# A perceiver block on one core: the gate's logits from VectorE products and one matmul with ones, in place of four matmuls with the token's column

## The chip, the cores and the metric

The kernel runs on one core of one Trainium2 chip. The metric is the device time of one execution in microseconds (us); the number given for a kernel is the median of its runs.

## What is computed

The reference, cut to what matters. There are 16 batches (`B`), 128 tokens (`T`), width 512 (`D`), and a context of 2048 rows.

```python
x = x + xattn(layernorm(x), ctx)          # softmax(x @ ctx.T) @ ctx, per batch
x = x + attn(layernorm(x), ...)           # 16 heads of 32, rope, causal, output projection Wc
x = x + ffn(layernorm(x), Wr, A, Bw)

def ffn(x, Wr, A, Bw):                    # 8 experts (E), 2 chosen (K), rank 64 (R)
    gates = _gates(x[:, 0, :], Wr)        # from token 0 of the batch alone
    mid = einsum('blh,erh->belr', x, A)
    expert_out = einsum('belr,ehr->belh', mid, Bw)
    return x + einsum('be,belh->blh', gates, expert_out)

def _gates(cls_tok, Wr):
    logits = cls_tok @ Wr.T               # 8 logits, each a sum over 512 channels
    ...                                   # softmax over the two largest
```

## The kernel before

The five engines run in parallel, each through a fixed order of steps written out by hand. A step is a letter; `FIRST` and `ROUND` hold the letters of each engine, and `in_order` walks them: first the opening sequence, then the same round again and again. Engines meet only at counting semaphores; `go.wait_ge` leaves out a wait that the engine has already passed.

The context (64 MB) is read twice, once transposed for the scores and once straight for the values. Each batch has 16 pieces of 128x1024 fp32: pieces 0 to 7 for the scores, 8 to 15 for the values. A piece goes through a pipeline:

- SyncE (`piece`, L241) issues its DMA into one of 6 raw buffers. SyncE's queue is one line: what stands behind a waiting step waits as well.
- ScalarE (`high_part`, L469) makes its rounded high part, into one of 5 buffers.
- VectorE (`low_part`, L613) or GpSimd (`low_part`, L824) subtracts to get the low part. `LOW_BY` gives pieces 3, 7, 11 and 15 to GpSimd, the other twelve to VectorE.
- TensorE uses both parts: `score_piece` (L309, L310, L312) and `value_piece` (L335, L336, L338).

Work of three batches is interleaved in a round. While the feed-forward part of batch b is computed, TensorE projects batch b+1 for self attention (`project_in`, L282 to L284) and takes scores of batch b+2. I call the stretch from the gate of batch b to the gate of batch b+1 "round b".

The steps near the gate, in TensorE's order `...nfSgppSpmSrreSs`:

- `n`, `f`: transposes of the normed tokens of batch b+1 and of the third norm of batch b (L275). ScalarE copies the latter to SBUF as `ffn_tokensT` (`third_copy`, L570).
- `S`: a score piece. `g`: the gate (L437). `p`: projections. `m`: the first expert product (L445). `r`: transposes of roped q and k. `e`: the second expert product (L451), which waits for VectorE's `scale_middle` (L790).

VectorE's order there is `...nfLaLgirLMQLrLLMmv...`: `a` is `normed_low` (L691), `L` a low part, `g` the choice of the two largest logits (L771, L773, L774), `i` the two shares (L778 to L783, behind an exponential of ScalarE, L574), `r` the rope products (L702, L704), `M` a move of scores (L637), `m` is L790 and `v` is L711.

GpSimd adds up the rope parts (`rope_sum`, L840) and then takes the low part of score piece 7, in its order `...r1rLL...`.

SyncE's order is `PPPPOPPPPPxEPPPPPPP`. `E` (`experts`) waits for `picked`, the signal of the gate's choice, reads the two indices into registers and issues four DMAs (L254, L257). The `P` right behind it is piece 10 of batch b+2. On VectorE the low part of that piece is the third-last step before `m` (the second `L` of `rLLMm`).

Bank `bank_b[3]` holds in turn the transposes, the logits, the middle product and the expert output.

Of the kernel before, what the change touches and what calls it, by code (L numbers as in the profile page):

```python
# [7 lines left out]
ALU, ACT, AX = mybir.AluOpType, mybir.ActivationFunctionType, mybir.AxisListType  # L8

P = 128  # L10
# [3 lines left out]
E, R = 8, 64  # L14
KD = D // P
# [38 lines left out]
ROUND = {  # L54
    "pe": "eSsTTTVtVtVvTvtVVtvVQvVyVoSSSSnfSgppSpmSrr",
    "act": "TETxxHEmmxTxmHHTmHHQyHHHHnfHHHgrrHHvqkuHHEE",
    "dve": "NsTsTsLsLRhhcTchLThccLylLXoLMnfLaLgirLMQLrLLMmvezM",
    "pool": "LLvLL23r1r",
    "sp": "PPPPOPPPPPxEPPPPPPP",
}  # L60
# [4 lines left out]
def in_order(engine, steps):  # L65

    taken, skip = dict.fromkeys(steps, 0), dict(SKIP[engine])
    total = {letter: NB * ROUND[engine].count(letter) + ONCE.get(engine + letter, 0) for letter in steps}

    def take(letter):  # L70
        if taken[letter] < total[letter]:
            steps[letter](taken[letter])
            taken[letter] += 1

    for letter in FIRST[engine]:
        take(letter)
    while taken != total:
        for letter in ROUND[engine]:
            if skip.get(letter, 0):
                skip[letter] -= 1  # L80
            else:
                take(letter)
# [20 lines left out]
def perceiver(nc, x, ctxT, ctx, wdT, up, wc, expA, expB, const_t, ident_t, out):  # L103
    with ExitStack() as stack:
        def sb(name, shape, dt=F32):
            return stack.enter_context(nc.sbuf_tensor(name, shape, dt))

        def ps(name, shape, dt=F32):
            return stack.enter_context(nc.psum_tensor(name, shape, dt))

        def sem(name):
            return stack.enter_context(nc.semaphore(name))
# [16 lines left out]
        tT3 = sb("ffn_tokensT", [P, D])  # L129
# [18 lines left out]
        cosb, sinb, mask, slot, wr = (const[:, a:b] for a, b in zip(CONST_AT, CONST_AT[1:]))  # L148
# [11 lines left out]
        top = sb("gate_top", [P, 8])  # L160
        topi = sb("gate_index", [P, 8], U32)
        gt = sb("gate_scratch", [P, 8])

        bank_s = [ps(f"bank_scores{i}", [P, 512]) for i in range(2)]
        bank_o = ps("bank_cross_out", [P, 512])
# [3 lines left out]
        bank_b = [ps(f"bank_self{i}", [P, 512]) for i in range(4)]  # L169
# [4 lines left out]
        const_landed, ident_landed, up_landed = sem("constants_landed"), sem("identity_landed"), sem("up_landed")  # L174
# [7 lines left out]
        gate_logits, mids, ffn_raw, folded = sem("gate_logits"), sem("mids"), sem("ffn_raw"), sem("folded")  # L182
# [4 lines left out]
        third_copied, gate_exp, w_high = sem("third_copied"), sem("gate_exp"), sem("weights_high")  # L187
# [7 lines left out]
        v_rest, self_max, p_low = sem("v_rest"), sem("self_max"), sem("p_low")  # L195
        y_moved, y_ready = sem("y_moved"), sem("y_ready")
        attended, residual, picked, gate_diff = sem("attended"), sem("residual"), sem("picked"), sem("gate_diff")
        gates_ready = sem("gates_ready")
        mid_scaled, summed, w_low, powm_set = sem("mid_scaled"), sem("summed"), sem("weights_low"), sem("minus_half_set")
        mask_ready = sem("mask_ready")  # L200

# [2 lines left out]
        ones_set = sem("ones_set")  # L204

        def f32(ap):
            return ap.bitcast(F32)
# [62 lines left out]
        def tensor(eng):  # L270
            go = Once(eng)
# [160 lines left out]

            def gate(b):
                go.wait_ge(third_copied, b + 1)
                go.wait_ge(const_landed, 16)
                for c in range(KD):
                    last = eng.matmul(bank_b[3][:, 0:E], tT3[:, c * P:c * P + 1].to_broadcast([P, P]),  # L437
                                      wr[:, c * E:(c + 1) * E], start=c == 0, stop=c == KD - 1)
                last.then_inc(gate_logits, 1)

            def middle(b):
                go.wait_ge(experts_landed, 64 * (b + 1))
# [6 lines left out]
            def experts_out(b):  # L449
# [3 lines left out]
            in_order("pe", {"Q": query, "S": score_piece, "T": turn_prob, "V": value_piece, "W": fold,  # L453
                            "n": turn_normed, "p": project_in, "r": turn_roped, "s": self_scores, "t": turn_self,
                            "v": self_values, "y": turn_y, "o": project_out, "f": turn_third, "g": gate,
                            "m": middle, "e": experts_out})

# [128 lines left out]
        def vector(eng):  # L586
            go, steps = Once(eng), [0]
            part = lambda n: vp[:, :, n * DH:(n + 1) * DH]

            def step(instruction):  # L590
                instruction.then_inc(dve_step, 1)
                steps[0] += 1

            def last_step():
                go.wait_ge(dve_step, steps[0])
# [159 lines left out]
            def third_norm(b):  # L755
# [6 lines left out]
                go.wait_ge(normed_third, b + 1)  # L762
                eng.tensor_tensor(x1, x1, xn3[:, :], ALU.add).then_inc(residual, 1)

            def gate(b):
                logits = bank_b[3][:, 0:E]
                go.wait_ge(gate_logits, b + 1)
                if b:
                    go.wait_ge(experts_landed, 64 * b)
                    go.wait_ge(mid_scaled, b)  # L770
                step(eng.max(top[:, :], logits))  # L771
                last_step()
                eng.max_index(topi[:, :], top[:, :], logits).then_inc(picked, 1)  # L773
                eng.tensor_tensor(gt[:, 0:1], top[:, 1:2], top[:, 0:1], ALU.subtract).then_inc(gate_diff, 1)  # L774
# [17 lines left out]
            def sum_out(b):  # L792
# [10 lines left out]
                             "N": whole_max, "R": whole_sum, "T": prob_low, "X": cross_out, "n": second_norm,  # L803
                             "W": weight_low, "a": normed_low, "r": rope, "v": value_rest, "s": self_maxima,
                             "h": self_low, "c": combine, "y": y_low, "o": attend, "f": third_norm,
                             "g": gate, "i": gate_shares, "m": scale_middle, "e": sum_out})

        def gpsimd(eng):  # L810
            go = Once(eng)
            part = lambda n: vp[:, :, n * DH:(n + 1) * DH]

            def inverse_root(which, var, b, rstd):
                s = st[:, which, :]
                go.wait_ge(powm_set, 1)
                go.wait_ge(var, b + 1)
                eng.tensor_tensor(s[:, 11:12], s[:, 10:11], powm[:, :], ALU.pow).then_inc(rstd, 1)  # L818

            def low_part(k):  # L820
                full, i = divmod(k, LOW_BY.count("p"))
                n = full * NPB + [m for m in range(NPB) if LOW_BY[m] == "p"][i]
                go.wait_ge(ctx_high, n + 1)
                eng.tensor_tensor(lo[:, n % SPLIT, :], raw[:, C_PLACE[n] % RAW, :], f32(hi[:, n % SPLIT, :]),  # L824
                                  ALU.subtract).then_inc(low_pool, 1)

            def first_root(b):
                inverse_root(0, var_first, b, rstd_first)

            def second_root(b):  # L830
                inverse_root(1, var_second, b, rstd_second)

            def third_root(b):
                inverse_root(2, var_third, b, rstd_third)

            def rope_sum(k):
                b, j = divmod(k, 2)
                dst, rot = heads(qk[:, j, :]), rope_b[:, j * H:(j + 1) * H, :]
                go.wait_ge(rope_parts, 2 * b + j + 1)
                eng.tensor_tensor(dst[:, :, DHE:DH], dst[:, :, DHE:DH], rot, ALU.add).then_inc(roped, 1)  # L840

            def value_low(b):
                go.wait_ge(v_mid, b + 1)
                eng.tensor_tensor(part(0), heads(residue[:, :]), part(1), ALU.subtract).then_inc(v_low, 1)

            eng.memset(vp[:, :, 3 * DH:VW], 1.0).then_inc(ones_set, 1)
            in_order("pool", {"L": low_part, "1": first_root, "2": second_root, "3": third_root, "r": rope_sum,
                              "v": value_low})

        with nc.Block() as block:  # L850
            @block.sync
            def _(eng):
                sync(eng)

            @block.tensor
            def _(eng):
                tensor(eng)

            @block.scalar
            def _(eng):  # L860
                scalar(eng)

            @block.vector
            def _(eng):
                vector(eng)

            @block.gpsimd
            def _(eng):
                gpsimd(eng)
# [46 lines left out]
```

## Time and profile before

| | |
|---|---|
| median of 3 runs | 861.06 us (858.03, 861.06, 864.07) |
| the profiled execution, its own time | 858.95 us |
| its span in the profile | 857.2 us (1.75 us lie around the span) |
| TensorE matmul busy | 790.2 us, 92% of the span |
| TensorE weight load busy | 632.8 us, 74% |
| VectorE busy | 671.4 us, 78% |
| ScalarE busy | 520.0 us, 61% |
| GpSimd busy | 291.8 us, 34% |
| mean granted TensorE clock | 0.969 of full |

Matmuls are pipelined, so that the record of one overlaps the next; a 128x512 matmul has a record of 0.39 us and starts 0.23 us after the one before. "PEld" is TensorE's weight load. The value in square brackets at the end of a timeline row is the engine's idle time before it, and what ended it.

### The profile page before, as it was taken

The page shows a single profiled execution, that of the slowest core. Times are in us where ns is not written, and L with a number is a line of the kernel's source. Part 1 is how long each engine was busy: PE and PEld are TensorE (multiplying, and loading weights), DVE is VectorE, ACT ScalarE, POOL GpSimd, SP SyncE. Part 2 cuts the span into 40 slices and gives each one's busy share as a digit, 9 for nine tenths or more (in the row PEclk, how much of TensorE's full clock was granted, in tenths as well). Part 3 has the DMA queues.
Part 4 walks back from the last instruction along what each step waited for, and adds up shares of the span by engine and source line. Part 5 has one row for each costly group of instructions (what it writes and reads, how often), then busy time and mean ns, then how long its engine had stood idle before and what let it go on. Part 6 is the DMA issues. An engine that isn't in the chain of part 4 may idle for free.

```text
span 857.2 us, 13475 instructions
## 1 busy us (share of the span) xinstructions
PE 790.2 (92%) x4768; PEld 632.8 (74%) x4768; DVE 671.4 (78%) x1329; ACT 520.0 (61%) x959; POOL 291.8 (34%) x165
## 2 busy tenths in 40 slices
PE   4898999998999999999999999999999999999863
PEld 3787767786877787787778777787778787777642
DVE  3557797888889798888888897988888897978342
ACT  3455854848576684948486665849485766747230
POOL 1112434243353524244243535242342535322100
PEclk9989999999999999999999999999999999999865
DMA  8666736455565565765565655656556755560101
GB/s 292 239 228 237 262 136 238 147 185 193 173 239 181 204 200 164 240 194 191 182 246 172 221 174 197 221 171 226 179 210 184 242 190 195 187 206 28 26 13 37
DMA packets 63442, 159.64 MB, mean 186 GB/s; under 512 B 22288, under 2 KB 22544, under 8 KB 63376
## 3 DMA queue, kind: packets, MB, share of 16 engines
q1 hardware_dynamic: 62944, 158.36, 56.1%
q8 instruction: 38, 0.62, 0.3%
q10 hardware_dynamic: 432, 0.43, 0.1%
q14 instruction: 28, 0.23, 0.1%
HBM read 154.57 MB, written 4.19 MB: 185 GB/s over the span
## 4 chain that ended last, share of the span: by engine, by line
PE 71%; DVE 14%; issue 7%; ACT 4%; DMA 3%; SPq 1%; POOL 0%; ACTq 0%; POOLq 0%; DVEq 0%
PE bank_cross_out L335 6%; PE bank_cross_out L338 6%; PE bank_cross_out L336 6%; PE bank_scores L312 6%; PE bank_scores L309 5%; PE bank_scores L310 5%; PE bank_self L282 5%; PE bank_self L275 5%; PE bank_self L284 4%; DVE ctx_low L613 4%; PE bank_self L283 4%; PE bank_scores L275 4%; PE bank_self L349 3%; DVE stats L599 3%; PE bank_transposed L275 2%
## 5 line engine op out<-in xcount | busy, mean ns | idle before, releaser
L469 ACT ACTIVATE ctx_high<-ctx_raw 128x1024 fp32r<-128x1024 f32 x256 | 263.4, 1073 | 78.4 <-PE bank_scores L312 38.1
L824 POOL TENSOR_TENSOR ctx_low<-ctx_raw,ctx_high 128x1024 fp32r<-128x1024 f32 x64 | 172.8, 2699 | 306.6 <-ACT ctx_high L469 306.6
L613 DVE TENSOR_TENSOR ctx_low<-ctx_raw,ctx_high 128x1024 fp32r<-128x1024 f32 x192 | 245.4, 1282 | 12.2 <-ACT ctx_high L469 12.0
L309 PE MATMUL bank_scores<-ctx_high,cross_qT_high 128*128 128x512 f32 x256 | 111.2, 434 | 1.4 <-DVE cross_qT_low L630 1.4
L335 PE MATMUL bank_cross_out<-ctx_high,cross_probT_high 128*128 128x512 f32 x256 | 110.2, 430 | 0.7 <-DVE cross_probT_low L655 0.7
L312 PE MATMUL bank_scores<-ctx_low,cross_qT_high 128*128 128x512 f32 x256 | 103.5, 404 | 2.8 <-DVE ctx_low L613 2.8
L840 POOL TENSOR_TENSOR qk_roped<-qk_roped,rope_scratch 128x256 f32<-128x256 f32 x32 | 49.1, 1533 | 156.2 <-DVE qk_roped L704 156.2
L310 PE MATMUL bank_scores<-ctx_high,cross_qT_low 128*128 128x512 f32 x256 | 101.8, 398 | 0.0
L338 PE MATMUL bank_cross_out<-ctx_low,cross_probT_high 128*128 128x512 f32 x256 | 101.4, 396 | 0.0
L336 PE MATMUL bank_cross_out<-ctx_high,cross_probT_low 128*128 128x512 f32 x256 | 100.5, 393 | 0.0
L818 POOL TENSOR_TENSOR stats<-stats,minus_half 128x1 f32<-128x1 f32 x48 | 53.0, 1105 | 71.6 <-DVE stats L603 71.6
L282 PE MATMUL bank_self<-wqkv_high,tokensT_high 128*128 128x512 f32 x192 | 77.1, 402 | 0.0
L551 ACT ACTIVATE self_scores<-bank_self,self_max 128x128 f32<-128x128 f32 x256 | 74.1, 434 | 3.4 <-DVE self_max L718 3.4
L284 PE MATMUL bank_self<-wqkv_high,tokensT_low 128*128 128x512 f32 x192 | 75.6, 394 | 0.0
L283 PE MATMUL bank_self<-wqkv_low,tokensT_high 128*128 128x512 f32 x192 | 75.4, 393 | 0.0
L312 PEld LDWEIGHTS bank_scores<-ctx_low,cross_qT_high 128*128 128x128 f32 x256 | 49.1, 192 | 20.5 <-DVE ctx_low L613 9.0
L309 PEld LDWEIGHTS bank_scores<-ctx_high,cross_qT_high 128*128 128x128 f32 x256 | 49.3, 193 | 12.9 <-issue 3.6
L310 PEld LDWEIGHTS bank_scores<-ctx_high,cross_qT_low 128*128 128x128 f32 x256 | 49.4, 193 | 12.3 <-issue 3.6
L718 DVE TENSOR_REDUCE self_max<-bank_self 128x4 f32<-128x512 f32 x64 | 43.4, 684 | 18.0 <-PE bank_self L395 18.0
L338 PEld LDWEIGHTS bank_cross_out<-ctx_low,cross_probT_high 128*128 128x128 f32 x256 | 48.3, 189 | 11.0
L275 PE MATMUL bank_scores<-identity,cross_prob 128*128 128x128 f32 x256 | 41.1, 284 | 14.4 <-DVE cross_probT_low L655 10.4
L335 PEld LDWEIGHTS bank_cross_out<-ctx_high,cross_probT_high 128*128 128x128 f32 x256 | 48.7, 190 | 7.3 <-DVE cross_probT_low L655 0.9
(105 smaller groups left out, 1487.2 us busy)
## 6 DMA issues: line engine op xcount, KB each, us to landing
ctx_raw<-ctxT SPq DMA_DIRECT2D x128, 512.0 KB, 4.3
ctx_raw<-ctxN SPq DMA_DIRECT2D x128, 512.0 KB, 4.6
ctx_raw<-wdT SPq DMA_DIRECT2D x12, 512.0 KB, 4.3
x_in<-x SPq DMA_DIRECT2D x16, 256.0 KB, 4.9
expert_A<-expA SPq DMA_DIRECT2D x32, 128.0 KB, 2.6
expert_B<-expB SPq DMA_DIRECT2D x32, 128.0 KB, 2.9
out<-x_normed_third SPq DMA_DIRECT2D x16, 256.0 KB, 4.2
ctx_raw<-wc SPq DMA_DIRECT2D x2, 512.0 KB, 3.9
```

The costliest lines, as they stand in the source:

```text
L275: last = eng.transpose(bank[:, i * P:(i + 1) * P], tile, ident[:, :])
L282: eng.matmul(bank[:, :], sh, wh, start=c == 0, stop=False)
L284: last = eng.matmul(bank[:, :], sl, wh, start=False, stop=c == KD - 1)
L309: eng.matmul(bank, qh, th, start=kk == 0, stop=False)
L310: eng.matmul(bank, ql, th, start=False, stop=False)
L312: last = eng.matmul(bank, qh, tl, start=False, stop=kk == 3)
L335: eng.matmul(bank_o[:, :], ph, vh, start=g == 0 and tile == 0, stop=False)
L336: eng.matmul(bank_o[:, :], pl, vh, start=False, stop=False)
L338: last = eng.matmul(bank_o[:, :], ph, vl, start=False, stop=g == NCH - 1 and tile == 3)
L469: eng.activation(hi[:, n % SPLIT, :], raw[:, slot, :], ACT.Copy).then_inc(ctx_high, 1)
L613: eng.tensor_tensor(lo[:, n % SPLIT, :], raw[:, C_PLACE[n] % RAW, :], f32(hi[:, n % SPLIT, :]), ALU.subtract).then_inc(low_dve, 1)
L824: eng.tensor_tensor(lo[:, n % SPLIT, :], raw[:, C_PLACE[n] % RAW, :], f32(hi[:, n % SPLIT, :]), ALU.subtract).then_inc(low_pool, 1)
```

## The change

VectorE gets a new step, `gate_product`, between `a` and the `L` that follows. It waits for ScalarE's copy of the third tokens, multiplies token 0's value in every partition and channel group with the router's weights (32 products in each partition) and sums each group of four. TensorE's gate then waits for those sums and adds them over the partitions by one matmul with a tile of ones, which GpSimd sets once at the start.

```diff
-    "dve": "NsTsTsLsLRhhcTchLThccLylLXoLMnfLaLgirLMQLrLLMmvezM",
+    "dve": "NsTsTsLsLRhhcTchLThccLylLXoLMnfLaGLgirLMQLrLLMmvezM",
...
+        gprod = sb("gate_products", [P, E, KD])
+        gsum = sb("gate_channel_sums", [P, E])
+        ones = sb("ones", [P, P])
...
             def gate(b):
                 go.wait_ge(third_copied, b + 1)
-                go.wait_ge(const_landed, 16)
-                for c in range(KD):
-                    last = eng.matmul(bank_b[3][:, 0:E], tT3[:, c * P:c * P + 1].to_broadcast([P, P]),
-                                      wr[:, c * E:(c + 1) * E], start=c == 0, stop=c == KD - 1)
-                last.then_inc(gate_logits, 1)
+                go.wait_ge(ones_set, 2)
+                go.wait_ge(gate_products, b + 1)
+                eng.matmul(bank_b[3][:, 0:E], ones[:, :], gsum[:, :], start=True, stop=True).then_inc(gate_logits, 1)
...
+            def gate_product(b):
+                token0 = tT3[:, :].rearrange("p (c t) -> p c t", c=KD)[:, :, 0]
+                go.wait_ge(third_copied, b + 1)
+                go.wait_ge(const_landed, 16)
+                if b:
+                    go.wait_ge(gate_logits, b)
+                step(eng.tensor_tensor(gprod[:, :, :], token0.unsqueeze(1).to_broadcast([P, E, KD]),
+                                       wr.rearrange("p (c e) -> p e c", c=KD), ALU.mult))
+                last_step()
+                eng.tensor_reduce(gsum[:, :], gprod[:, :, :], AX.X, ALU.add).then_inc(gate_products, 1)
...
+            eng.memset(ones[:, :], 1.0).then_inc(ones_set, 1)
```

## Rows read from the trace of the kernel before

**Rows 1.** The page: TensorE's granted clock in 40 slices, and the chain's shares.

```profile
PEclk9989999999999999999999999999999999999865
...
PE 71%; DVE 14%; issue 7%; ACT 4%; DMA 3%; SPq 1%; POOL 0%; ACTq 0%; POOLq 0%; DVEq 0%
```

**Rows 2.** The chain in order of time (start, us): gates of rounds 1 to 3.

```profile
182.30 0.80 PE bank_self L437 x8
...
232.03 0.79 PE bank_self L437 x8
...
279.45 0.79 PE bank_self L437 x8
```

**Rows 3.** Timeline around the gate of round 8 (start, duration, engine).

```profile
515.58 0.59 ACT L570 ACTIVATE ffn_tokensT<-bank_self 128x512 f32<-128x512 f32 x1
...
516.33 1.22 DVE L613 TENSOR_TENSOR ctx_low<-ctx_raw,ctx_high 128x1024 fp32r<-128x1024 f32 x1
...
516.49 1.08 PEld L437 LDWEIGHTS bank_self<-constants,ffn_tokensT 128*128 128x128 f32 x8
...
517.52 0.47 PE L282 MATMUL bank_self<-wqkv_high,tokensT_high 128*128 128x512 f32 x1
...
517.71 0.17 DVE L771 MAX8 gate_top<-bank_self 128x8 f32<-128x8 f32 x1 [0.16 <-PE bank_self L437]
...
519.13 0.15 DVE L778 TENSOR_SCALAR gate_scratch<-gate_scratch 128x1 f32<-128x1 f32 x1 [0.92 <-ACT gate_scratch L574]
...
520.99 0.49 DVE L702 TENSOR_TENSOR rope_scratch<-bank_self,constants 128x128 f32<-128x128 f32 x2 [1.14 <-ACT qk_roped L519]
```

**Rows 4.** VectorE's groups by form: busy us, mean ns of one, idle before.

```profile
L718 DVE TENSOR_REDUCE self_max<-bank_self 128x4 f32<-128x512 f32 x64 | 43.4, 684 | 18.0 <-PE bank_self L395 18.0
...
L648 DVE TENSOR_REDUCE cross_row_inverse<-cross_row_sums 128x1 f32<-128x4 f32 x16 | 2.4, 150 | 0.0
L774 DVE TENSOR_TENSOR gate_scratch<-gate_top 128x1 f32<-128x1 f32 x16 | 2.3, 141 | 0.0
```

**Rows 5.** Round 8, timelines of SyncE and ScalarE: piece 10 issued, and its high part.

```profile
522.27 1.05 SPq L241 DMA_DIRECT2D ctx_raw<-ctxN  x2
```

```profile
526.71 1.06 ACT L469 ACTIVATE ctx_high<-ctx_raw 128x1024 fp32r<-128x1024 f32 x1 [2.08 <-DMA ctx_raw<-ctxN]
```

**Rows 6.** Round 8, timelines of VectorE, GpSimd and TensorE's weight load, up to `e`.

```profile
526.50 1.64 POOL L840 TENSOR_TENSOR qk_roped<-qk_roped,rope_scratch 128x256 f32<-128x256 f32 x1 [0.40 <-DVE qk_roped L704]
```

```profile
527.80 1.42 DVE L613 TENSOR_TENSOR ctx_low<-ctx_raw,ctx_high 128x1024 fp32r<-128x1024 f32 x1 [0.25 <-ACT ctx_high L469]
528.11 3.35 POOL L824 TENSOR_TENSOR ctx_low<-ctx_raw,ctx_high 128x1024 fp32r<-128x1024 f32 x1
...
529.76 0.34 DVE L790 TENSOR_SCALAR midT<-bank_self,gate_scratch 128x128 f32<-128x128 f32 x1
...
530.21 0.30 PEld L451 LDWEIGHTS bank_self<-expert_B,midT 128*128 128x128 f32 x2
```

**Rows 7.** Timeline of round 1: the same three steps.

```profile
193.53 2.38 POOL L824 TENSOR_TENSOR ctx_low<-ctx_raw,ctx_high 128x1024 fp32r<-128x1024 f32 x1
...
193.70 3.28 DVE L613 TENSOR_TENSOR ctx_low<-ctx_raw,ctx_high 128x1024 fp32r<-128x1024 f32 x1 [0.73 <-ACT ctx_high L469]
...
197.91 1.12 PE L451 MATMUL bank_self<-expert_B,midT 128*128 128x512 f32 x2 [2.01 <-DVE midT L790]
```

**Rows 8.** Timelines of rounds 4 and 9: the same two low parts, and piece 10's high part.

```profile
338.06 1.23 DVE L613 TENSOR_TENSOR ctx_low<-ctx_raw,ctx_high 128x1024 fp32r<-128x1024 f32 x1 [0.48 <-ACT ctx_high L469]
338.12 3.39 POOL L824 TENSOR_TENSOR ctx_low<-ctx_raw,ctx_high 128x1024 fp32r<-128x1024 f32 x1
```

```profile
573.78 1.06 ACT L469 ACTIVATE ctx_high<-ctx_raw 128x1024 fp32r<-128x1024 f32 x1 [1.70 <-DMA ctx_raw<-ctxN]
```

```profile
575.56 3.35 POOL L824 TENSOR_TENSOR ctx_low<-ctx_raw,ctx_high 128x1024 fp32r<-128x1024 f32 x1
```

**Rows 9.** Timeline of round 14: the gate's matmuls.

```profile
799.26 1.87 PE L437 MATMUL bank_self<-constants,ffn_tokensT 128*128 128x8 f32 x8 [0.69 <-ACT ffn_tokensT L570]
```

More of the change, by code:

```diff
@@ L197, in perceiver @@
         attended, residual, picked, gate_diff = sem("attended"), sem("residual"), sem("picked"), sem("gate_diff")
-        gates_ready = sem("gates_ready")
+        gates_ready, gate_products = sem("gates_ready"), sem("gate_products")
         mid_scaled, summed, w_low, powm_set = sem("mid_scaled"), sem("summed"), sem("weights_low"), sem("minus_half_set")
@@ L805, in vector @@
                              "h": self_low, "c": combine, "y": y_low, "o": attend, "f": third_norm,
-                             "g": gate, "i": gate_shares, "m": scale_middle, "e": sum_out})
+                             "G": gate_product, "g": gate, "i": gate_shares, "m": scale_middle, "e": sum_out})
         def gpsimd(eng):
```

## The prediction

> **What bounds the kernel now.** I read the page first: TensorE has 71% of the chain that ended last and VectorE 14% [rows 1]. Then the chain in order of time. Its gates show a strict round: from the gate of round 1 to that of round 2 are 49.73 us, from there to the gate of round 3 only 47.42 us [rows 2], and the ten rounds after that lie between 47.42 and 47.65 us. In a 47.4 us round TensorE goes from matmul to matmul almost without a gap; what it waits for (a low part of VectorE, a probability tile) was itself released by TensorE a few us earlier. So the loop is TensorE's, and time taken out of it comes off every round, unless something that does not follow TensorE ends last. Two things in the profile tell where that can be: the timeline around the gate, and the timeline around `e`, where three engines meet within a tenth of a us.
>
> **TensorE's part of the gate.** The old gate has eight weight loads (two passes for each fp32 matmul), the first at 516.49; the first projection matmul stands at 517.52 [rows 3]. That is 0.22 from load to first matmul and eight passes at 0.10 us, 1.03 us in all. The new gate has one matmul, two passes: 0.22 + 0.20 = 0.42 us from its load to the projection. Without a wait this saves 0.60 us.
>
> **VectorE's part.** The new step goes in at 516.33, where the low part starts now [rows 3]. ScalarE's copy ends at 515.58 + 0.59 = 516.17, so the new step's wait is over by then. The product has 32 elements a partition. No row has that size: 128x1 takes 0.141 us [rows 4], which is the lower bound, and a whole 128x512 reduce (0.684) is the far upper one. The slope from the two reduces is (684 - 150)/508 = 1.05 ns per element, so I take 0.14 + 0.03 = 0.18 for the product and 0.150 + 0.03 = 0.18 for the reduce, plus 0.04 for the wait between them: done at 516.73. TensorE's load then starts at about 516.75, 0.26 after it could, and the projection at 517.17: 0.35 us earlier than now. I call this D, with bounds 0 (VectorE's two steps take 0.35 longer) and 0.60 (no wait). Queued behind TensorE's new wait are the projections, then all else of the round, so this wait costs fully; it is already in D.
>
> **What is queued behind the new step on VectorE.** The low part moves from 516.33 to 516.65, as the next instruction starts about 0.08 before the reduce ends. The largest-of-8 step has an idle time of 0.16 before it [rows 3], and could have started 0.08 before the low part's end, so of 0.32 us only about 0.08 reach it: `picked` comes 0.08 us later. I call this L. The shares wait 0.92 us for ScalarE and the rope products 1.14 us [rows 3], so beyond `g` VectorE is on TensorE's time again. The sum D + L does not depend on how long the new step is. If it ends g after the copy, the projection starts at g + 0.02 + 0.42 after it, against 517.52 - 516.17 = 1.35 now, so D = 0.91 - g. The choice starts at g - 0.08 + 1.22 - 0.08, against 517.71 - 516.17 = 1.54 now, so L = g - 0.48. D + L = 0.43 us, and with g = 0.56 it is 0.35 + 0.08.
>
> **What does not follow TensorE.** SyncE's expert loads wait for `picked`, and piece 10 is issued right behind them, at 522.27; ScalarE waits 2.08 us for it and makes its high part from 526.71 to 527.77 [rows 5]. This branch hangs on the choice and on DMA latency and moves by +L. VectorE takes the low part at 527.80. Just then GpSimd's rope sum ends, which follows TensorE, and its next step, a low part too, starts at 528.11 [rows 6]. Who is first matters. In round 8 VectorE is first, by 0.31 us: its low part takes 1.42 and GpSimd's 3.35. In round 1 GpSimd is first, by 0.17 us: its low part takes 2.38, VectorE's 3.28, and TensorE stands 2.01 us at `e` waiting for L790 [rows 7]. Two of these instructions do not run together; the second stands until the first is done. L790 otherwise ends at 530.10 with the load of `e` at 530.21 [rows 6]: no cover. Round 1 is the one that is 49.73 us long instead of 47.4, so such a round costs 2.28 us. "SBUF — State Buffer" of the Trainium skill, section "Who interferes with whom", has this rule: a VectorE instruction with two SBUF inputs and a GpSimd one that reads SBUF exclude each other, and issue order decides who is blocked. The trace agrees (1.42 against 3.28 us).
>
> In the profiled execution rounds 0, 1 and 13 are of this blocked kind. In rounds 2 to 12 VectorE is first each time, but by how much? The start of GpSimd's low part less the end of piece 10's high part is 0.72 us in round 9 [rows 8] and between 0.64 and 0.77 in the five rounds like it (2, 5, 6, 7, 12); VectorE can start about 0.04 after that end. In the other five piece 10 lands late, VectorE waits for it, and it starts 0.42, 0.06, 0.31, 0.17 and 0.05 us ahead of GpSimd (rounds 3, 4, 8, 10, 11; the row of round 4 is in [rows 8], of 8 in [rows 6]). The change moves GpSimd's start by -D and piece 10 by +L, so each margin shrinks by D + L = 0.43 us. Six rounds keep theirs; four lose it; round 3, with 0.42, stands on the edge, and I count it as lost. So five more rounds are blocked.
>
> **The sum**, against the profiled execution's own 858.95 us:
> - rounds 0, 1, 13, blocked already: all in them follows TensorE, -0.36 each, -1.1;
> - rounds 14 and 15 have no scores beside them and run the gate at the lower clock: PEclk falls to 8, 6, 5 tenths in the last slices [rows 1], and the eight passes take 1.87 instead of 0.95 us [rows 9]. There TensorE and VectorE are idle before the gate, so the new chain is 0.40 on VectorE, 0.06 of hand-overs, and two passes of 0.22: it replaces 1.75 by 0.86, -0.9 each, -1.8;
> - six open rounds: -0.36 each, -2.2;
> - five newly blocked rounds: +2.28 - 0.36 = +1.92 each, +9.6.
>
> 858.95 - 1.1 - 1.8 - 2.2 + 9.6 = 863.5 us. In general it is 852.1 + 2.28 k, with k newly blocked rounds. The median of the runs before, 861.06, lies 2.1 above the profiled execution, about one blocked round, and the two other runs lie 3.0 to each side; so landing times vary and a usual run has somewhat more late pieces than the profiled one. I add half a round: 864.6 us.
>
> The memset of the ones costs GpSimd something once, before its first step at 9.2 us, when it waits for VectorE; I cost it at nothing, and without that cover at under 0.3 us.
>
> **Rivals.**
> 1. The order at piece 10 is kept (the landing gets no later against the rope sum than its margins allow, or the new TensorE wait is longer than I think, so that D + L is near 0.2): k is 0 to 2, and the time 852.1 to 856.7. For it: D + L rests on tenths read from one round. Against it: margins of 0.05 and 0.06 are lost even then.
> 2. The order flips in nearly all rounds: k = 8 to 11, 870.4 to 877.2 us, slower than before. It decides from D + L = 0.6, which is reached when TensorE does not wait at all (D = 0.6) or `picked` slips by 0.3 because the choice's waits are served late. For it: six margins lie together between 0.60 and 0.73. Against it: both cannot grow, by the argument above.
> 3. The change does not save TensorE time at all, because VectorE's step starts late (D = 0, L = 0.4): the same margins are lost, and open rounds gain nothing: 858.95 - 1 (rounds 14 and 15) + 2.28 x 5 = 869.4.
> 4. No such coupling: the saving passes everywhere, with D = 0.6 even: 858.95 - 14 x 0.6 - 1.8 = 848.8 us, faster by 1.4%. Against it: the 2.01 us at `e` in round 1.
>
> **How the numbers follow.** About 1% (8.6 us, 852.5 to 869.7) is what a measurement of this kernel tells from no change. Forecast (k = 3 to 7, 859 to 868): 0.58. Rival 1: 0.17, of which a few hundredths lie below 852.5. Rival 2: 0.12, all slower by over 1%. Rival 3: 0.07, half of it over 1%. Rival 4: 0.06, faster. The range leaves out rival 4 and the top of rival 2: 853 to 872. Faster by over 1%: 0.09. Slower by over 1%: 0.16. Within: 0.75.
>
> **What would show it.** The gate: two weight loads and a TensorE wait of about a quarter us on the new reduce; the projection some 1.0 us after the copy's end instead of 1.35. The choice: 0.1 us later. Piece 10: in some five of rounds 2 to 12 GpSimd's low part takes 2.4 us and VectorE's some 3.2, with TensorE idle 2 us at `e` and a round of 49.4; the others 47.1. If all rounds were 47.1 long, rival 1 or 4 holds; if the rounds without a block were 47.4 or more, the step D failed.

## The result, and the profile after

The changed kernel takes 879.72 us (median of 4 runs, 874.67 to 884.54), the kernel before 862.57 us (4 runs, 858.03 to 864.82): ratio 1.0243, 95% interval 1.0192 to 1.0293. It is 2.4% slower; the forecast was 864.6 us with a range up to 872. The profiled execution took 884.54 us, its span is 882.7 us.

The page's granted clock and the shares of the chain, which answer to [rows 1]:

```profile
PEclk9989999999999999999999999999999999999865
...
PE 56%; DVE 18%; issue 10%; DMA 7%; ACT 6%; SPq 2%; POOL 0%; ACTq 0%; POOLq 0%; DVEq 0%
```

TensorE's share of the chain fell from 71% to 56%; VectorE, ScalarE and the DMA took it. Something now stands ahead of TensorE that did not before. The clock row looks unchanged, but a 9 there stands for 90% or more of a slice of 22 us, and the falls shown below last only a few us.

First the gate, in the timeline of round 5 of the changed kernel (columns: start, duration, engine). The rows answer to [rows 3].

```profile
380.20 0.59 ACT L571 ACTIVATE ffn_tokensT<-bank_self 128x512 f32<-128x512 f32 x1
...
380.95 0.21 DVE L772 TENSOR_TENSOR gate_products<-ffn_tokensT,constants 128x32 f32<-128x32 f32 x1
381.19 0.19 DVE L775 TENSOR_REDUCE gate_channel_sums<-gate_products 128x8 f32<-128x32 f32 x1
381.29 1.22 DVE L614 TENSOR_TENSOR ctx_low<-ctx_raw,ctx_high 128x1024 fp32r<-128x1024 f32 x1
381.49 0.30 PEld L440 LDWEIGHTS bank_self<-gate_channel_sums,ones 128*128 128x128 f32 x2 [0.43 <-issue]
...
381.74 0.48 PE L285 MATMUL bank_self<-wqkv_high,tokensT_high 128*128 128x512 f32 x1
...
382.42 0.17 DVE L783 MAX8 gate_top<-bank_self 128x8 f32<-128x8 f32 x1
```

The copy ends at 380.79. The first projection matmul stands 0.94 us behind it instead of 1.35, the choice 1.63 instead of 1.53 (read unrounded). So the saving is real: D = 0.41 us, L = 0.10 us, in each of rounds 0 to 13.

Then `e`, in the same round: GpSimd's low part of piece 7, VectorE's of piece 10, L802 (`scale_middle`, L790 before) and TensorE's second expert product L452 (L451 before). They answer to [rows 6], and look like [rows 7].

```profile
392.32 2.38 POOL L836 TENSOR_TENSOR ctx_low<-ctx_raw,ctx_high 128x1024 fp32r<-128x1024 f32 x1
392.50 3.28 DVE L614 TENSOR_TENSOR ctx_low<-ctx_raw,ctx_high 128x1024 fp32r<-128x1024 f32 x1 [0.73 <-ACT ctx_high L470]
...
396.31 0.34 DVE L802 TENSOR_SCALAR midT<-bank_self,gate_scratch 128x128 f32<-128x128 f32 x1
...
396.71 1.13 PE L452 MATMUL bank_self<-expert_B,midT 128*128 128x512 f32 x2 [2.01 <-DVE midT L802]
```

GpSimd is first by 0.18 us, VectorE's low part takes 3.28 us, and TensorE stands for 2.01 us. That is so in nine of rounds 2 to 12, where the first trace of before has none; only rounds 8 and 10 are open. Below, windows of rounds 2, 3, 5, 6 and 8 (a round runs here from the end of one copy to the end of the next; columns: length, busy time and count of TensorE, its weight load, VectorE, ScalarE and GpSimd, granted clock, DMA share, GB/s). The last row, from 533.08, is round 8.

```profile
230.70:280.01 49.31, 46.20 (x282) 36.50 (x281) 41.85 (x85) 31.78 (x61) 17.89 (x10) 1.00 0.59 192
280.01:331.48 51.47, 47.88 (x282) 37.38 (x281) 44.28 (x85) 31.89 (x61) 18.09 (x10) 0.97 0.57 185
380.78:430.09 49.31, 46.20 (x282) 36.52 (x281) 42.53 (x85) 31.80 (x61) 17.88 (x10) 1.00 0.58 192
430.09:481.57 51.48, 47.90 (x282) 37.38 (x281) 44.24 (x85) 31.89 (x61) 18.08 (x10) 0.97 0.56 185
533.08:580.13 47.05, 45.95 (x282) 36.40 (x281) 40.48 (x85) 31.67 (x61) 18.94 (x10) 1.00 0.61 200
```

Three kinds of round stand there: open, 47.05 us (before: 47.44); blocked, 49.31; and a third kind of 51.5, which the prediction does not have. Its column of the granted clock says 0.97. From round 0 to round 12 the clock is below full in blocked rounds of 50.9 us or more, and in no other. The next windows are the 4 us from the start of `e` in round 5 and in round 6 of the changed kernel.

```profile
396.70:400.70 4.00, 3.99 (x34) 2.41 (x37) 2.56 (x6) 2.96 (x4) 1.75 (x1) 1.00 0.97 378
446.05:450.05 4.00, 4.00 (x9) 2.31 (x10) 2.66 (x3) 1.58 (x2) 1.79 (x1) 0.57 0.98 378
```

```profile
446.03 1.84 PE L452 MATMUL bank_self<-expert_B,midT 128*128 128x512 f32 x2 [2.01 <-DVE midT L802]
```

TensorE stood 2.01 us in both. In round 6 the granted clock is then 0.57 on average, for most of the stretch the lower of the two levels (1.2 instead of 2.4 GHz): `e` takes 1.84 us instead of 1.13, and the 12 matmuls from the start of `e` on take 4.94 us instead of 3.32. (Only 9 instead of 34 fall into the window, because many short ones follow right behind these 12.) The trace of before had this once, in round 0; below are the same 4 us of its round 0 and, for comparison, of its round 1, which was blocked too and kept the full clock:

```profile
145.70:149.70 4.00, 3.94 (x8) 2.30 (x8) 2.63 (x4) 1.58 (x2) 1.71 (x1) 0.57 1.02 404
197.80:201.80 4.00, 3.88 (x30) 2.30 (x34) 2.66 (x7) 2.85 (x4) 1.65 (x1) 1.00 0.98 383
```

With these kinds the time adds up. Rounds 2 to 12 last 522.1 us before and 549.8 after. After, it is 2 open (47.04), 3 blocked (49.31), 4 blocked with the clock down (51.49: 3, 6, 7 and 9) and 2 more of these with 50.90 (11 and 12): 94.1 + 147.9 + 206.0 + 101.8 = 549.8. The last two kinds differ in a second meeting of VectorE and GpSimd. In round 6 GpSimd's next low part starts 0.25 us ahead of VectorE's first norm (L608), which then takes 2.40 us; in round 11 it starts 0.38 us behind it and the norm takes 0.54. The rest of the span changes by -2.2 us.

### The profile page after: what moved, and what is told of

Same layout as the page of the kernel before. It is cut to its first block, busy times and chain, and to the rows that moved or that the text cites. A ratio compares the mean times of both kernels' runs of the same rounds, so it can differ in the third digit from the quotient of the medians.

```text
span 882.7 us, 13331 instructions
## 1 busy us (share of the span) xinstructions
PE 793.8 (90%) x4672; PEld 626.1 (71%) x4672; DVE 693.8 (79%) x1361; ACT 520.7 (59%) x959; POOL 284.3 (32%) x166
## 4 chain that ended last, share of the span: by engine, by line
PE 56%; DVE 18%; issue 10%; DMA 7%; ACT 6%; SPq 2%; POOL 0%; ACTq 0%; POOLq 0%; DVEq 0%
DMA ctx_raw<-ctxN 6%; PE bank_cross_out L338 6%; PE bank_cross_out L341 6%; PE bank_cross_out L339 6%; DVE ctx_low L614 6%; PE bank_scores L315 4%; PE bank_scores L278 4%; PE bank_self L278 4%; PE bank_scores L312 3%; PE bank_scores L313 3%; PE bank_self L352 3%; PE bank_self L285 3%; DVE stats L600 2%; PE bank_self L452 2%; PE bank_self L287 2%
## 5 line engine op out<-in xcount | busy, mean ns | idle before, releaser
L470 ACT ACTIVATE ctx_high<-ctx_raw 128x1024 fp32r<-128x1024 f32 x256 | 263.2, 1072 | 99.9 <-PE bank_scores L315 49.3
L836 POOL TENSOR_TENSOR ctx_low<-ctx_raw,ctx_high 128x1024 fp32r<-128x1024 f32 x64 | 164.4, 2569 | 346.6 <-ACT ctx_high L470 346.6
L614 DVE TENSOR_TENSOR ctx_low<-ctx_raw,ctx_high 128x1024 fp32r<-128x1024 f32 x192 | 257.1, 1340 | 22.3 <-ACT ctx_high L470 22.3
L312 PE MATMUL bank_scores<-ctx_high,cross_qT_high 128*128 128x512 f32 x256 | 115.4, 451 | 1.4 <-DVE cross_qT_low L631 1.4
L315 PE MATMUL bank_scores<-ctx_low,cross_qT_high 128*128 128x512 f32 x256 | 105.6, 412 | 2.8 <-DVE ctx_low L614 2.8
L313 PE MATMUL bank_scores<-ctx_high,cross_qT_low 128*128 128x512 f32 x256 | 104.2, 407 | 0.0
L852 POOL TENSOR_TENSOR qk_roped<-qk_roped,rope_scratch 128x256 f32<-128x256 f32 x32 | 49.1, 1533 | 150.1 <-DVE qk_roped L705 150.1
L638 DVE TENSOR_SCALAR_CACHE_REDUCE cross_prob<-bank_scores 128x512 f32<-128x512 f32 x64 | 43.8, 684 | 12.8 <-PE bank_scores L315 12.8
```

Of the source, the lines that this page charges most:

```text
L312: eng.matmul(bank, qh, th, start=kk == 0, stop=False)
L313: eng.matmul(bank, ql, th, start=False, stop=False)
L315: last = eng.matmul(bank, qh, tl, start=False, stop=kk == 3)
L470: eng.activation(hi[:, n % SPLIT, :], raw[:, slot, :], ACT.Copy).then_inc(ctx_high, 1)
```

## The experiments

**Where piece 10 stands in SyncE's queue.** The piece's issue can stand ahead of the expert loads: with the order below it is issued 0.8 us before the copy's end in both kernels, where it was issued 6.1 us behind it, so its buffer is free by then. That is done to both kernels.

```diff
-    "sp": "PPPPOPPPPPxEPPPPPPP",
+    "sp": "PPPPOPPPPPxPEPPPPPP",
```

> The kernel before, with SyncE's order changed in one place: piece 10's issue stands ahead of the expert loads instead of behind them. Theory (the order of two low parts at piece 10 sets the block): piece 10 lands some 6 us earlier, VectorE's low part is first in every round, rounds 0, 1 and 13 lose their block, and the profiled execution takes 858.95 - 2 x 2.3 - 4.7 (round 0, whose matmuls also ran at half the clock) = about 850 us. Rival (TensorE's stall at e belongs to these rounds for another reason, such as the rope sum or the expert loads): unchanged, 858 to 862 us.

> The changed kernel with the same swap in SyncE's order. Theory: no round is blocked, and the 0.41 us that the projection stands earlier comes off each of 14 rounds, 0.9 off each of the last two: 850 - 5.7 - 1.8 = 842.5 us, 5.5 to 8 us below the kernel before with the swap. Rival 1 (the new step costs VectorE time that ends last elsewhere in the round): it stays at or above the kernel before with the swap. Rival 2 (the block has nothing to do with piece 10): it stays near 880 us.

Measured: 847.0 us (844.63 to 851.15, 4 runs) for before with the swap, 841.98 us (837.44 to 843.55, 4 runs) for the changed kernel with it; the profiled executions took 851.15 and 843.55. No round is blocked in either, and both profiled times lie about 1 us above the theory's (850 and 842.5). Their difference is 7.6 us; that of the medians is 5.0, a little under the 5.5 to 8 expected. In the changed kernel piece 10's high part now ends 9.2 us after the copy instead of 11.4 to 12.9; the DMA lands some 3 us behind the copy, and the high part now waits for its turn on ScalarE. VectorE is first by 0.63 us in all of rounds 0 to 13 of both kernels, here in round 5 of the changed one:

```profile
375.95 1.75 DVE L614 TENSOR_TENSOR ctx_low<-ctx_raw,ctx_high 128x1024 fp32r<-128x1024 f32 x1
376.59 3.35 POOL L836 TENSOR_TENSOR ctx_low<-ctx_raw,ctx_high 128x1024 fp32r<-128x1024 f32 x1
```

Round 5 of the kernel before with the swap, then round 5 of the changed kernel with it (windows):

```profile
367.01:414.45 47.44, 46.36 (x288) 37.19 (x287) 40.70 (x83) 31.78 (x61) 18.85 (x10) 1.00 0.61 199
```

```profile
365.02:412.08 47.06, 45.96 (x282) 36.45 (x281) 40.94 (x85) 31.80 (x61) 18.85 (x10) 1.00 0.61 202
```

VectorE is busier by 0.24 us a round and the round is shorter by 0.38. So the change does what it says and gains, once the race is out. The pair was run again, with more runs of each:

> The changed kernel with piece 10 issued ahead of the expert loads, in more rounds of timing, beside the same swap without the change. Theory: 840 to 843 us, 5 to 7.5 us (0.6 to 0.9%) below its partner, with no overlap. Rival: no difference from the partner.

> The kernel before with the same swap, as partner: 846 to 850 us.

Measured: 840.12 us (837.5 to 844.1, 6 runs), ratio to before 0.9811 (0.9757 to 0.9866), against 849.37 us (844.23 to 850.89, 11 runs), ratio 0.9907 (0.9874 to 0.9941). The intervals do not touch. The changed kernel with the swap is the fastest of all that ran: some 9 us, 1.1%, below its partner and 1.9% below the kernel before. No single run of the one reaches into the other's (highest 844.1, lowest 844.2). The gap is larger than the 5 to 7.5 us expected, and not all of it is the change's. The profiled executions differ by 10.2 us, of which 3.3 lie ahead of the first gate's copy, where the change does nothing: that copy ends at 123.7 us in this trace and at 129.6 in the other trace of the same kernel. From there on the difference is 6.9 us.

**Delaying the choice, with TensorE's gate left alone.** One instruction on VectorE ahead of the choice, in the kernel before:

```diff
                 go.wait_ge(mid_scaled, b)
+            eng.tensor_scalar(idle[:, :], const[:, 0:1].to_broadcast([P, D]), 1.0, None, ALU.mult)
             step(eng.max(top[:, :], logits))
```

> The kernel before, with one idle VectorE instruction of 0.54 us ahead of the choice of the two largest logits; nothing else, and TensorE's gate stays as it was. Its result is not used. VectorE's idle times right behind the choice are 0.92 and 1.14 us. Theory: the choice, the expert loads and piece 10 come 0.54 to 0.6 us later (L = 0.55, D = 0), which is more than all margins but those of the on-time rounds and takes these to the edge; 8 to 10 of rounds 2 to 12 are blocked: 858.95 + 9 x 2.28 = 879 us, and up to 10 more from the lower clock. Rival (the idle time covers it, VectorE's extra work is free): 859 to 863 us.

Measured: 878.96 us (868.13 to 886.65, 4 runs), where the kernel before took 849.56 to 868.85 on the same chip (7 runs, median 866.84). The instruction delayed the choice by 0.34 us, not by 0.54 (it starts 1.53, the choice 1.87 after the copy). Sixteen times 0.34 us on an engine that idles 0.92 and 1.14 us right after it cost 12 us by the medians. In its trace, which is of the slowest of the four, GpSimd is first in eight of rounds 2 to 12, and the clock falls in six of these. The rival, that idle time covers the work, fell. The same instruction together with the swap:

> The kernel before with the idle VectorE instruction ahead of the choice (it delays the choice by 0.34 us) and with piece 10 issued ahead of the expert loads. Theory: the extra instruction acts on the time only through the landing of piece 10, so here it costs nothing: 845 to 849 us, the same as the kernel before with the swap (847.0). Rival (extra VectorE time hurts by itself): 5 us or more above it.

Measured: 849.38 us (848.43 to 850.78, 7 runs), against 847.0 and 849.37 of the kernel without the instruction; that is 0.4 us above the range expected and far from the rival's 5. Its rounds are 47.43 us, equal to those without. So VectorE's extra time costs nothing measurable by itself; it costs through the landing of piece 10.

**Both halves of the change alone.** First VectorE's step, with the old four matmuls:

```diff
 def gate(b):                                  # TensorE
     go.wait_ge(third_copied, b + 1)
-    go.wait_ge(ones_set, 2)
-    go.wait_ge(gate_products, b + 1)
-    eng.matmul(bank_b[3][:, 0:E], ones[:, :], gsum[:, :], start=True, stop=True).then_inc(gate_logits, 1)
+    ...                                       # the four matmuls of before
```

> One part of the change alone: VectorE's new step stands in its place, but its sums are not used, and TensorE's gate is that of the kernel before. D = 0. The choice waits for the old matmuls at 1.50 us after the copy, or for the low part: the low part now ends 0.40 us later, so the choice comes 0.2 us later (L = 0.1 to 0.2). Theory: margins shrink by 0.15: two or three more rounds blocked than in the kernel before, 3 to 8 us slower than it. Rival (VectorE's step is covered by its idle time): no difference.

Measured: 860.31 us (852.72 to 866.1, 10 runs), ratio to before 1.0026 (0.9982 to 1.0069). The choice is 0.10 us later, as in the changed kernel. The interval holds both the rival and the lower end of the theory, so the times decide nothing. Its trace, of one of the slowest of the ten runs (866.04), has rounds 2, 3 and 4 blocked. Then TensorE's part, where VectorE's order is also that of before, without `G`:

```diff
 def gate(b):                                  # TensorE
     go.wait_ge(third_copied, b + 1)
     go.wait_ge(ones_set, 2)
-    go.wait_ge(gate_products, b + 1)
-    eng.matmul(bank_b[3][:, 0:E], ones[:, :], gsum[:, :], start=True, stop=True).then_inc(gate_logits, 1)
+    go.wait_ge(const_landed, 16)
+    eng.matmul(bank_b[3][:, 0:E], ones[:, :], wr[:, 0:E], start=True, stop=True).then_inc(gate_logits, 1)
```

> The other part of the change alone: TensorE's gate is one matmul with ones, but it multiplies a part of the router's weights and waits only for the copy; VectorE has no new step. The logits are therefore not those of the token, and the same two experts are taken in every batch. D = 0.60. The choice waits for the low part instead of the matmuls and comes 0.2 us earlier (L = -0.2). D + L = 0.4. Theory (the margin shrinks by TensorE's gain as well as by VectorE's delay): 4 to 8 of rounds 2 to 12 are blocked although no engine has more work than before, and the time is 860 to 878 us, 10 us or more above what the saved 0.6 us a round promises (849 us). Rival (only VectorE's new step does the harm): 846 to 852 us.

Measured: 862.61 us (852.8 to 870.25, 10 runs), ratio to before 1.0028 (0.9983 to 1.0073). TensorE's projection stands 0.67 us earlier and the choice 0.25 us earlier; no engine has more work. The logits are not those of the token, so this kernel computes something else. An open round of it is 46.75 us long, 0.7 below before, so 14 of them should give 10 us, and it gives none. Of rounds 2 to 12 seven are blocked in its trace, which too is of a slower run (865.91). Round 7 of it:

```profile
480.61 2.39 POOL L836 TENSOR_TENSOR ctx_low<-ctx_raw,ctx_high 128x1024 fp32r<-128x1024 f32 x1
481.17 2.91 DVE L614 TENSOR_TENSOR ctx_low<-ctx_raw,ctx_high 128x1024 fp32r<-128x1024 f32 x1 [1.11 <-ACT ctx_high L470]
...
485.01 1.13 PE L452 MATMUL bank_self<-expert_B,midT 128*128 128x512 f32 x2 [2.01 <-DVE midT L802]
```

Saving TensorE time pulls GpSimd's start forward, by more than the choice and piece 10 gain, and that alone loses the race. VectorE's step alone cost 2 us or nothing, TensorE's alone cost its whole gain, and the two shrink the same margin.

**Order or late landing?** One wait more on GpSimd in the changed kernel. Piece 10 lands as late as ever, but VectorE goes first.

```diff
 def low_part(k):                              # GpSimd
     go.wait_ge(ctx_high, n + 1)
+    if n >= 2 * NPB and n % NPB == 7:
+        go.wait_ge(low_dve, low_count(n + 3, "d"))
```

> The changed kernel with one wait more: GpSimd's low part of piece 7 starts only after VectorE's low part of piece 10, in batches 2 to 15. Piece 10 lands as late as before. Theory (what costs 2.3 us is the order of the two, not the late landing itself): no round is blocked; a late landing costs only the time by which it passes 11.4 us after the copy, 0.1 to 1.5 us, some 5 us in all: 842.5 + 5 = 848 us, at most 853. Rival (the late landing costs by itself): 870 us or more.

Measured: 850.44 us (847.47 to 853.46, 7 runs), ratio to before 0.9927 (0.9901 to 0.9952). Round 5 of it:

```profile
380.89 1.23 DVE L614 TENSOR_TENSOR ctx_low<-ctx_raw,ctx_high 128x1024 fp32r<-128x1024 f32 x1 [0.67 <-ACT ctx_high L470]
...
382.27 2.38 POOL L838 TENSOR_TENSOR ctx_low<-ctx_raw,ctx_high 128x1024 fp32r<-128x1024 f32 x1 [1.45 <-DVE ctx_low L614]
...
383.05 1.12 PE L452 MATMUL bank_self<-expert_B,midT 128*128 128x512 f32 x2
...
384.70 0.19 PEld L315 LDWEIGHTS bank_scores<-ctx_low,cross_qT_high 128*128 128x128 f32 x1 [0.49 <-POOL ctx_low L838]
```

ScalarE's part comes 0.67 us late here; TensorE loses nothing at `e` (up to 1.0 us in other rounds) and 0.49 at the score piece that waits for GpSimd. Rounds 0 to 12 are 47.4 to 48.6 us, and the clock falls in none. The swap takes the changed kernel from 879.7 (876.2 in the second measurement, below) to 842.0 us; this one wait takes it to 850.4 and so gives back 26 to 29 of these 34 to 38 us (27 by the ratios to before, 1.0243 and 0.9927, each taken on its own chip). The order was most of the cost. The other 8 us are the late landing and GpSimd's later start together; no run parts the two.

**The clock.** TensorE is kept at work while it would stand at `e`:

```diff
 def experts_out(b):                           # TensorE
+    if b < NB - 2:
+        go.wait_ge(crossed, b + 2)
+        for i in range(9):
+            eng.matmul(bank_o[:, :], w_hi[:, 0, 0:P], w_hi[:, 0, 0:D], start=True, stop=True)
     go.wait_ge(mid_scaled, b + 1)
```

> The changed kernel with nine matmuls of 128x512 in a free bank (2.05 us, result not used) ahead of TensorE's second expert product in rounds 0 to 13, so that TensorE works while it would stand idle in a blocked round. Theory (the clock falls because of the stall): no round of 51.5 us is left; blocked rounds are 49.3 to 49.5 us, open ones 49.1; the profiled execution takes 127.9 + 14 x 49.3 + the tail of 97 (after the gate of round 14: 61 us) = 875 to 882 us with no spread from the clock. Rival (the clock falls by itself): some rounds remain at 51.3 to 51.9 us.

Measured: 873.72 us (871.78 to 876.04, 4 runs), ratio to before 1.0206 (1.0162 to 1.0251); the profiled execution took 874.77, at the lower end of what was expected. Windows of its rounds 4 to 6:

```profile
327.25:376.57 49.32, 48.21 (x291) 38.08 (x290) 42.15 (x85) 31.79 (x60) 17.89 (x10) 1.00 0.60 194
376.57:425.86 49.29, 48.19 (x291) 38.09 (x290) 42.57 (x85) 31.79 (x60) 17.87 (x10) 1.00 0.59 192
425.86:475.20 49.34, 48.24 (x291) 38.10 (x290) 42.35 (x85) 31.80 (x60) 17.87 (x10) 1.00 0.59 193
```

Its rounds 0 to 12 are 49.3 to 49.6 us long, seven of rounds 2 to 12 with GpSimd first; none is 51.5, and the granted clock is 1.00 from round 0 to round 12. The open rounds are 49.5 us, not the 49.1 expected. With 2 us more work for TensorE in each of 14 rounds the kernel is no slower than the changed kernel without it (876.18 and 879.72 us; the ratios to before, 1.0206 and 1.0243, are too near to call it faster). The stall brings the clock down, and the fall costs 1.6 to 2.2 us on top of the stall's 1.9. The other traces agree. Over the 14 kept traces, rounds 0 to 12 hold 47 stalls of 2.0 us at `e`, and the clock fell in 27 of these rounds; it fell in none of the 135 others, those with stalls of up to 1.0 us in the run with the added wait among them.

**The two kernels once more.**

> The changed kernel once more, for a second trace of it. Theory: the number of blocked rounds varies with the landing of piece 10 and is 5 to 10 of rounds 2 to 12; the time is 851.4 + 2.28 for each blocked round + about 2 for each round in which the clock falls. Rival (the nine blocked rounds belong to fixed batches, by their data): the same rounds are blocked as in the first trace.

> The kernel before once more, for a second trace of it. Open after eight runs is how far the nine blocked rounds come from the margins that shrank and how far from chance in the landing. Theory (the first trace of it was a lucky one): among rounds 2 to 12 one to four are blocked, and the end of piece 10's high part lies later on average than the 11.44 us after the copy that the first trace has, nearer to 11.6, so that the changed kernel's landing is not really later by more than 0.1. Rival (the change itself makes the landing later): again 0 or 1 blocked, average 11.4 to 11.5.

Measured: the changed kernel 876.18 us (875.7 to 881.43, 4 runs); its trace has eight of rounds 2 to 12 blocked and 6, 7 and 9 open, where the first trace has 8 and 10 open; the clock falls in four of the eight. It is not the batch that decides. The kernel before 855.64 us (853.0 to 858.16, 8 runs); its trace has one blocked round of 2 to 12:

```profile
332.72 2.38 POOL L824 TENSOR_TENSOR ctx_low<-ctx_raw,ctx_high 128x1024 fp32r<-128x1024 f32 x1
332.87 3.31 DVE L613 TENSOR_TENSOR ctx_low<-ctx_raw,ctx_high 128x1024 fp32r<-128x1024 f32 x1 [0.71 <-ACT ctx_high L469]
...
337.11 0.70 PE L451 MATMUL bank_self<-expert_B,midT 128*128 128x512 f32 x1 [2.00 <-DVE midT L790]
```

More telling are its margins, here as VectorE's start ahead of GpSimd's: 0.63, 0.04, -0.15, 0.43, 0.38, 0.48, 0.63, 0.08, 0.35, 0.09 and 0.45 us in rounds 2 to 12. For the count the margin is taken, as in the prediction, from the end of piece 10's high part where VectorE did not wait for it. Taking D + L = 0.51 off then leaves two rounds open; taking it off those of the first trace leaves six.

## Why the prediction was wrong

- **The saving, D and L.** Right in kind, small errors in size: D = 0.41 instead of 0.35, because the projection follows the end of the new reduce by 0.36 us instead of 0.44. With TensorE's half alone, which does not wait for VectorE, D is 0.67 instead of 0.60, so the wait costs 0.26, as forecast. L = 0.10 instead of 0.08. The two new VectorE instructions take 0.21 and 0.19 us, with 0.18 each forecast. D + L is 0.51, not 0.43.
- **The coupling.** Right: GpSimd's start moves forward, piece 10 back, the margins shrink by the sum, and a lost margin stalls TensorE at `e` for 2.01 us. A plain blocked round costs 1.87 us against before (49.31 - 47.44), 1.92 forecast. The swap, the added wait and the two halves show each link. That the instruction issued first keeps the other out, which the prediction read from its rows and for which it named the Trainium skill ("SBUF — State Buffer", section "Who interferes with whom"), stands: GpSimd's and VectorE's low parts took 2.38 and 3.28 us with GpSimd first, and 3.35 and 1.75 with VectorE first (the swap). Made to start one after the other by the added wait, they took 1.23 and 2.38.
- **How many rounds.** This term failed: five were counted, nine came, eight in the second trace. The count took the margins of one execution for the kernel's. The size of D + L is not what failed: with 0.51 the first trace's margins still give five. The second trace of before has seven of its margins between 0.08 and 0.48 us, and by it nine are blocked. How many rounds are lost so depends strongly on where the margins of an execution lie, and the half round that was added for the spread of the runs was far too little. Four more blocked rounds are 4 x 2.28 = 9 us. How much of the nine is this spread, and how much a later landing in the changed kernel, stays open (below).
- **The price of a stall.** This term was missing: in six of the nine rounds the stall took the granted clock down, together (51.49 - 49.31) x 4 + (50.90 - 49.31) x 2 = 11.9 us. It was there to be read. Round 0 of before was 52.1 us long, 2.4 more than round 1; the prediction set both down as the same kind and took round 1's length as the price.
- **The ends.** The last part of the span, from the copy of round 13 on, went from 103.7 to 102.2 us: -1.5, with -2.2 forecast. The projection in round 14 stands 0.74 us earlier (1.04 us behind the copy instead of 1.78), where 0.9 was forecast for each of the last two rounds.
- **Range and chances.** 9 + 12 us on the sum of 863.5 give the 884.5 of the profiled execution; that they meet to the tenth is luck, as the smaller errors cancel. The rival with the order flipped in nearly all rounds was the outcome that came about, given 0.12, and priced at 870 to 877 us without the clock. Its condition, D + L = 0.6, was not met.

Open: what decides whether the clock falls after a stall of 2.0 us. It fell in six of the nine rounds in the first trace and in four of eight in the second, and the stall was 2.01 us in those with and without. Open too is whether the change makes piece 10 land later than by L: its high part ends on average 11.88 and 11.80 us after the copy in the two traces of the changed kernel, 11.44 and 11.54 in those of before, and L explains 0.10 of that. The second run of before does not settle it: one blocked round and 11.54 lie between what its theory and its rival expected. From piece 10's issue to the start of its high part (mean of rounds 2 to 12) it takes 4.59 and 4.39 us in the traces of the changed kernel and 4.25 and 4.35 in those of before; but 4.28 in the changed kernel with the nine matmuls and 4.68 in the kernel before with the delayed choice. So this time varies from trace to trace at least as much as between the two kernels.

## What to carry to other kernels

When two engines exclude each other and their start times lie within some tenths of a us, the order is a term of the time: list the margin of every round, and from more than one execution, before pricing a change that moves either side. A saving on the engine that bounds the loop moves its followers forward against everything that hangs on DMA latency, and can be lost by it, as TensorE's half was here. A transfer whose buffer is free should not stand in the queue behind one that waits for computed data: moving one letter here was worth 1% before the change and 4% after it. And where a stall is predicted, look for rounds of the trace that held the same stall and were longer still: they tell what it can cost beyond its own length.

## What the runs showed of the hardware that was not expected

- A stall of 2.0 us in TensorE that is otherwise busy for 46 of 49 us could bring its granted clock down (0.57 on average over the next 4 us in round 6) and could leave it at full (round 5); nine matmuls in the gap kept it at 1.00 in all of rounds 0 to 12.
- A low part on VectorE that was blocked took 2.1 to 3.5 us instead of 1.22, and ended 3.5 us after the start of GpSimd's: 2.4 us for GpSimd's instruction, then 1.1 for its own. With the order turned, GpSimd's took 3.35 instead of 2.38. Both losses are of the same kind; only one lies on TensorE's way.
- VectorE is held up in the open rounds too, by GpSimd's rope sum. In [rows 6] its low part starts at 527.80, while the rope sum runs (526.50 to 528.14), and ends at 529.22, 1.08 us after it. In every open round of 0 to 12, in all traces but the one with the added wait, it ends 1.08 to 1.18 us after the rope sum, though it starts up to 0.64 us ahead of the rope sum's end and sometimes only hundredths. So an earlier landing buys only its turn ahead of GpSimd's next instruction.
- The DMA of piece 10, issued at a time after the copy that repeats to about 0.03 us in most rounds, reached ScalarE 4.0 to 4.6 us later in rounds 2 to 12 of the first trace of before (4.9 in round 1) and 4.2 to 5.3 us in those of the changed kernel's first trace.
